# Six instead of four of sixteen scan states kept untransposed on GpSimd, with five buffers for the turned states, in a fused Mamba layer on eight cores

**Profile.** The page is one execution under the profiler, slowest core; times in us unless marked ns, Lnnn a source line. Parts: engine busy times, 40 slices in busy tenths (PEclk is TensorE's granted clock), DMA queues, the critical chain, the costliest instruction groups (busy, mean ns, idle before and its releaser), DMA issues.

```text
span 2753.8 us, 61866 instructions; the slowest of 8 cores (2693.3 to 2753.8 us)
## 1 busy us (share of the span) xinstructions
PE 2268.4 (82%) x20096; PEld 1482.2 (54%) x20096; DVE 2425.6 (88%) x1338; ACT 2080.6 (76%) x2538; POOL 1785.8 (65%) x1560
## 2 busy tenths in 40 slices
PE   2676777777788888988788888899988999999878
PEld 2354555545455555555455555566655666666533
DVE  1697999889999999999889998999989999999945
ACT  4576888768778888878678887887868887788722
POOL 0655655445767776677787776776787666676642
PEclk9898999989899999999889999987789787878777
DMA  6589999878999998999999899998988888888853
GB/s 139 96 145 167 172 166 174 142 130 145 194 190 188 199 194 172 180 179 198 193 192 180 181 189 174 200 203 175 210 160 172 165 180 181 180 175 184 164 161 100
DMA packets 1113449, 474.23 MB, mean 172 GB/s; under 512 B 1049584, under 2 KB 1049840, under 8 KB 1112944
## 3 DMA queue, kind: packets, MB, share of 16 engines
q1 hardware_dynamic: 1090640, 394.17, 77.1%
q0 software_dynamic: 22496, 76.10, 11.1%
HBM read 207.74 MB, written 57.44 MB: 96 GB/s over the span
## 4 chain that ended last, share of the span: by engine, by line
PE 31%; DVE 16%; DMA 15%; issue 15%; POOL 11%; ACT 9%; SPq 3%; DVEq 1%; ACTq 0%; POOLq 0%
DVE hb L965 15%; PE pM_t L561 10%; PE pY_t L544 4%; PE pM_t L593 4%; PE pX_b L524 3%; DMA hT_b<-hb 3%; PE pM_t L644 3%; DMA hT_a<-hb 3%; PE pX_a L524 3%; POOL CD L1059 3%; DMA hT_d<-hb 2%; DMA xres<-x 2%; POOL hb L1078 2%; SPq L353 2%; ACT dA_c L823 2%
## 5 line engine op out<-in xcount | busy, mean ns | idle before, releaser
L1078 POOL TENSOR_TENSOR hb<-hb,Cbc 128x1024 bf16<-128x1024 bf16 x256 | 544.1, 2125 | 111.8 <-DVE hb L965 82.1
L965 DVE TENSOR_TENSOR_SCAN hb<-dA_a,carry,pX_a 128x1024 bf16<-128x1024 f32 x192 | 447.0, 2328 | 45.3 <-DMA hT_a<-hb 34.3
L965 DVE TENSOR_TENSOR_SCAN hb<-dA_b,carry,pX_b 128x1024 bf16<-128x1024 f32 x192 | 448.6, 2337 | 34.7 <-ACT dA_b L823 19.7
L965 DVE TENSOR_TENSOR_SCAN hb<-dA_c,carry,pX_a 128x1024 bf16<-128x1024 f32 x192 | 447.8, 2332 | 30.3 <-PE pX_a L524 15.5
L965 DVE TENSOR_TENSOR_SCAN hb<-dA_d,carry,pX_b 128x1024 bf16<-128x1024 f32 x192 | 446.5, 2325 | 9.3 <-PE pX_b L524 5.9
L561 PE MATMUL pM_t<-xnT,wx 128*128 128x512 bf16 x1024 | 300.2, 434 | 8.9 <-DMA xnT<-h_xnT 5.0
L561 PE MATMUL pM_t<-xnT,wz 128*128 128x512 bf16 x1024 | 278.4, 409 | 0.8 <-ACT ff L838 0.8
L524 PE MATMUL pX_b<-BD,dtuT_b 128*128 128x128 bf16 x2048 | 176.5, 236 | 90.5 <-DVE hb L965 89.7
L524 PE MATMUL pX_a<-BD,dtuT_b 128*128 128x128 bf16 x2048 | 170.5, 231 | 80.0 <-DVE hb L965 77.2
L524 PE MATMUL pX_b<-BD,dtuT_a 128*128 128x128 bf16 x2048 | 169.3, 230 | 80.9 <-DVE hb L965 80.3
L524 PE MATMUL pX_a<-BD,dtuT_a 128*128 128x128 bf16 x2048 | 165.9, 227 | 74.4 <-DVE hb L965 64.6
(11 more groups left out here) (210 smaller groups left out, 5622.2 us busy)
## 6 DMA issues: line engine op xcount, KB each, us to landing
ygt<-h_yg SPq DMA_DIRECT2D x28, 512.0 KB, 5.3
xres<-x POOLq DMA_DIRECT2D x28, 512.0 KB, 6.6
wo_a<-h_WoU SPq DMA_DIRECT2D x25, 512.0 KB, 5.2
wo_b<-h_WoU SPq DMA_DIRECT2D x25, 512.0 KB, 4.9
wo_c<-h_WoU SPq DMA_DIRECT2D x25, 512.0 KB, 4.9
wo_d<-h_WoU SPq DMA_DIRECT2D x25, 512.0 KB, 5.0
wo_e<-h_WoU SPq DMA_DIRECT2D x25, 512.0 KB, 4.8
wo_f<-h_WoU SPq DMA_DIRECT2D x25, 512.0 KB, 5.2
```

The costliest lines, as they stand in the source:

```text
L965: vector.tensor_tensor_scan(out=hb[:, hb_of(g), :], data0=dA[g % NE][:], data1=pXt[g % 2][:], initial=first, op0=ALU.mult, op1=ALU.add).th ...
L1078: gpsimd.tensor_tensor(out=h, in0=h, in1=Cbc[:, k, :], op=ALU.mult).then_inc(gH, 1)
```

**Starting point.**

| what | value |
|---|---|
| median of 3 runs | 2729.26 us (2727.89 to 2744.1) |
| profiled execution: its time, and the span of its slowest core | 2755.74 us, 2753.8 us |
| VectorE, TensorE, ScalarE, GpSimd busy | 88%, 82%, 76%, 65% |
| VectorE idle just before its scans, all scan groups | 197.6 us |
| of it ended by a DMA transpose of hb (hT_a, hT_d, hT_b, hT_c) | 38.4 + 23.1 + 17.7 + 3.2 = 82.4 us |
| of it ended by exp on ScalarE (dA_b, dA_c, dA_d, dA_a) | 21.8 + 14.5 + 2.9 + 0.4 = 39.6 us |
| DMA busy share, 800 to 2000 us | 0.95 |
| softplus pieces on ScalarE (Abs, Relu, Exp, Ln) | 70.2 + 70.3 + 67.0 + 72.9 us |

**Task.**

```python
# per batch row: xn = layernorm(x), then
proj = xn @ W_in.T                       # x_s, z (2048 each), B_s, C_s (16 each), dt (64)
x_s = silu(causal_conv4(x_s) + conv_b)
dt = softplus(dt @ W_dt.T + b_dt)
A = -exp(A_log)                          # 2048 x 16
def step(h, inp):                        # h: 2048 channels x 16 states
    dA = exp(dt_t[..., None] * A)
    h = dA * h + dt_t[..., None] * b_t[:, None, :] * u_t[..., None]
    y = einsum('bdn,bn->bd', h, c_t)
y = scan(step) + u * D
y = y * silu(z)
out = x + layernorm(xn + y @ W_out.T) * ln_g + ln_b + (xn @ CB.T) * SCB / 127 + bias
```

**Change tried.** The states 2, 5, 7, 10, 13 and 15 stay untransposed in place of 3, 7, 11 and 15, so GpSimd makes six multiplications by C in a step and ten states are turned. The turned states rotate through five buffers of hb, and a scan waits for the transpose five turned states back, not three; the carries are saved with two reductions per eight states. A kept state is met by TensorE three states later (four before). Softplus becomes one ScalarE activation. The store of the gated result moves from GpSimd's queue to SyncE's. The two row sums of the layernorms are spread over two states on ScalarE, and some loads are issued at other states.

```diff
-NT = 12
+TURNED = (0, 1, 3, 4, 6, 8, 9, 11, 12, 14)
+KEPT = (2, 5, 7, 10, 13, 15)
+NT = len(TURNED)
+NKS = len(KEPT)
...
 def hb_of(g):
-    odd = g // 4 % 2
-    if kept(g % NS):
-        return 5 + odd
-    return (3, 4, 2)[g % 4] if odd else g % 4
+    return 5 + k_count(g) % 2 if kept(g % NS) else t_count(g) % 5
...
+def yg_store(s):
+    vw, vj = divmod(s - 1, NJ)
+    sync.wait_ge(gYG, s)
+    sync.dma_start(out=h_yg[:, vj, vw * T:(vw + 1) * T], in_=sz[(s - 1) % 2][:]).then_inc(qYS[(s - 1) % 2], 16)
...
                     if n == 8 and more:
-                        tensor.wait_ge(aFR, p + 1)
+                        tensor.wait_ge(aDT, p + 1)
...
-                    if s >= 0 and n in (7, 11, 15):
-                        do_y_kept(4 * s + (n - 7) // 4)
+                    if s >= 0 and n in (5, 8, 10, 13):
+                        do_y_kept(NKS * s + KEPT.index(n - 3))
+                    if s >= 1 and n == 0:
+                        do_y_kept(NKS * s - 2)
                     if s >= 1 and n == 2:
-                        do_y_kept(4 * s - 1)
+                        do_y_kept(NKS * s - 1)
...
-                    if n == 7 and more:
+                    if n == 9 and more:
                         scalar.wait_ge(pDT, p + 1)
-                        if s >= 1:
-                            scalar.wait_ge(gYG, s)
-                        if p == 0:
-                            scalar.wait_ge(qCS, 16 * NTB)
-                        scalar.activation(out=ysb[:], in_=pM[:], func=AF.Abs, bias=bdt[:, pj:pj + 1]).then_inc(aV, 1)
-                    if n == 8 and more:
-                        if p >= 1:
-                            scalar.wait_ge(qDT[(p - 1) % 2], 16 * ((p - 1) // 2 + 1))
-                        scalar.activation(out=dtu[:], in_=pM[:], func=AF.Relu, bias=bdt[:, pj:pj + 1]).then_inc(aFR, 1)
-                    if n == 9 and more:
-                        scalar.wait_ge(aV, 2 * p + 1)
-                        scalar.activation(out=ysb[:], in_=ysb[:], func=AF.Exp, scale=-1.0).then_inc(aV, 1)
-                    if n == 10 and more:
-                        scalar.wait_ge(aV, 2 * p + 2)
-                        scalar.activation(out=dt[p % 2][:], in_=ysb[:], func=AF.Ln, bias=cns[:, 2:3]).then_inc(aDT, 1)
+                        if p >= 2:
+                            scalar.wait_ge(gDTU, p - 1)
+                        scalar.activation(out=dt[p % 2][:], in_=pM[:], func=AF.Softplus, bias=bdt[:, pj:pj + 1]).then_inc(aDT, 1)
...
@@ scan, on VectorE
-                if kept(n) and g >= 8:
-                    vector.wait_ge(pYK, g // 4 - 1)
-                if not kept(n) and tc >= 3:
-                    vector.wait_ge(qH[(tc - 3) % NH], 16 * ((tc - 3) // NH + 1))
+                if kept(n):
+                    kc = k_count(g)
+                    if kc >= 2:
+                        vector.wait_ge(pYK, kc - 1)
...
+                else:
+                    tc = t_count(g) - 5
+                    if tc >= 0:
+                        vector.wait_ge(qH[tc % NH], 16 * (tc // NH + 1))
...
@@ the order of one step on GpSimd
                 if s >= 1:
-                    times_C(4 * s - 1)
+                    times_C(NKS * s - 1)
...
+                if 0 <= s < NSTEP:
+                    times_C(NKS * s)
...
                     gpsimd.tensor_tensor(out=sz[pv % 2][:], in0=ysb[:], in1=sz[pv % 2][:], op=ALU.mult).then_inc(gYG, 1)
-                    gpsimd.wait_ge(gYG, s)
-                    gpsimd.dma_start(out=h_yg[:, vj, vw * T:(vw + 1) * T], in_=sz[pv % 2][:]).then_inc(qYS[pv % 2], 16)
...
-                if 0 <= s < NSTEP:
-                    times_C(4 * s)
...
+                if 0 <= s < NSTEP:
+                    times_C(NKS * s + 1)
...
                 if 0 <= s < NSTEP:
-                    times_C(4 * s + 1)
...
+                    times_C(NKS * s + 2)
...
-                    gpsimd.tensor_tensor(out=dt[p % 2][:], in0=dt[p % 2][:], in1=dtu[:], op=ALU.add).then_inc(gDT, 1)
...
                 if 0 <= s < NSTEP:
-                    times_C(4 * s + 2)
+                    times_C(NKS * s + 3)
...
+                if 0 <= s < NSTEP:
+                    times_C(NKS * s + 4)
                 if t2 is not None:
                     gpsimd.wait_ge(aR2, 2 * t2 + 2)
```

More of the change, by code:

```diff
@@ L21 @@
 NG = NSTEP * NS
-NB = NG // 4
-NT = 12
+TURNED = (0, 1, 3, 4, 6, 8, 9, 11, 12, 14)
+KEPT = (2, 5, 7, 10, 13, 15)
+NT = len(TURNED)
+NKS = len(KEPT)
 NH = 4
@@ L56, in build_nc @@
     h_xnT = dscr("h_xnT", [128, NK, L], BF16)
-    h_C = dscr("h_C", [NW, 4, T], BF16)
+    h_C = dscr("h_C", [NW, NKS, T], BF16)
     h_yg = dscr("h_yg", [128, NJ, L], BF16)
@@ L74, in build_nc @@
             "pX", "pY", "pYK", "pXS", "pCV", "pDT", "pLN", "pZ", "pOU", "pT")]
-        aC, aE, aXS, aU, aDT, aZ, aYS, aOA, aOB, aST, aRS, aSM, aS2, aR2, aSQ, aV, aFR = [sem(n) for n in (
-            "aC", "aE", "aXS", "aU", "aDT", "aZ", "aYS", "aOA", "aOB", "aST", "aRS", "aSM", "aS2", "aR2", "aSQ", "aV", "aFR")]
+        aC, aE, aXS, aU, aDT, aZ, aYS, aOA, aOB, aST, aRS, aSM, aS2, aR2, aSQ = [sem(n) for n in (
+            "aC", "aE", "aXS", "aU", "aDT", "aZ", "aYS", "aOA", "aOB", "aST", "aRS", "aSM", "aS2", "aR2", "aSQ")]
         vC, vS, vK, vTI, vXN, vBD, vR, vT2, vO, vM = [sem(n) for n in (
             "vC", "vS", "vK", "vTI", "vXN", "vBD", "vR", "vT2", "vO", "vM")]
-        gK, gHU, gDT, gDTU, gYG, gTI, gXN, gR, gT2, gO, gSEQ, gXB, gFF, gLN, gDD, gCD, gH, gKC = [sem(n) for n in (
-            "gK", "gHU", "gDT", "gDTU", "gYG", "gTI", "gXN", "gR", "gT2", "gO", "gSEQ", "gXB", "gFF", "gLN", "gDD", "gCD", "gH", "gKC")]
+        gK, gHU, gDTU, gYG, gTI, gXN, gR, gT2, gO, gSEQ, gXB, gFF, gLN, gDD, gCD, gH, gKC = [sem(n) for n in (
+            "gK", "gHU", "gDTU", "gYG", "gTI", "gXN", "gR", "gT2", "gO", "gSEQ", "gXB", "gFF", "gLN", "gDD", "gCD", "gH", "gKC")]
         qC, qCW, qWS, qXL, qLN, qWx, qWz = [sem(n) for n in (
@@ L127, in build_nc @@
         CD = sb("CD", [128, NT, NTB, 128], BF16)
-        Cbc = sb("Cbc", [128, 4, T], BF16)
+        Cbc = sb("Cbc", [128, NKS, T], BF16)
         xs = sb("xs", [128, T + 4], F32R)
@@ L144, in build_nc @@
         ysb = sb("ysb", [128, T], F32)
-        Cev = ysb[0:4, 0:64].bitcast(BF16)
+        Cev = ysb[0:NKS, 0:64].bitcast(BF16)
         ygt = sb("ygt", [128, NJ, 128], BF16)
@@ L192, in kept, with k_count @@
         def kept(n):
-            return n % 4 == 3
+            return n in KEPT
         def t_count(g):
-            s, n = divmod(g, NS)
-            return NT * s + 3 * (n // 4) + n % 4
+            return NT * (g // NS) + TURNED.index(g % NS)
+        def k_count(g):
+            return NKS * (g // NS) + KEPT.index(g % NS)
         def hb_of(g):
-            odd = g // 4 % 2
-            if kept(g % NS):
-                return 5 + odd
-            return (3, 4, 2)[g % 4] if odd else g % 4
+            return 5 + k_count(g) % 2 if kept(g % NS) else t_count(g) % 5
         def carry_of(g):
[L210 to L213, removed]
+            c = g // NS % NJ * NS + g % NS // 8 * 8
+            return c + 5 + k_count(g) % 3 if kept(g % NS) else c + t_count(g) % 5
         NOQ = (NW - 1) * NJ
@@ L262, in wo_units @@
             return [6 * e + r for r in range(6)] if q // 2 % 2 == 0 else [11 - 6 * e - r for r in range(6)]
-        def crowded(s):
-            return s // NJ + 1 < NW and s % NJ >= NJ - 2
         def o_half(q):
@@ L330, in cbc_load @@
                 if w >= 1:
-                    sync.wait_ge(gH, 4 * (NJ * w - 1) + k + 1)
+                    sync.wait_ge(gH, NKS * (NJ * w - 1) + k + 1)
                 src = h_C[w, k:k + 1, :].to_broadcast([128, T])
@@ L376, in wz_load @@
                     sync.dma_start(out=wz[:], in_=h_Wz[p % NJ].rearrange("p (k c) -> p k c", c=128)).then_inc(qWzl, 16)
-            for k in range(4):
+            for k in range(NKS):
                 cbc_load(0, k)
@@ L398, in _ @@
                         turn_h(16 * s + n)
[L399 to L409, removed]
+                    if s >= 0 and j == NJ - 1 and w + 1 < NW and n in (8, 11, 14):
+                        cbc_load(w + 1, (n - 8) // 3)
+                    if s >= 1 and j == 0 and n in (1, 3, 6):
+                        cbc_load(w, {1: 3, 3: 4, 6: 5}[n])
+                    if q is not None and q % 2 == 1 and n in (0, 2, 4, 6, 8, 10):
+                        wo_load(6 + 3 * (q - 1) + n // 2)
                     if s == NJ - 1 and n in (5, 7, 9, 11, 13, 15):
                         wo_load((n - 5) // 2)
-                    if q is not None and q % 2 == 0 and n == (7 if j == 0 else 1):
+                    if q is not None and q % 2 == 0 and n == (9 if j == 0 else 1):
                         t = q // 2
@@ L436, in _ @@
                         sync.dma_start(out=h_xnT[:, :, tok(i)], in_=xnTt[:]).then_inc(qXS[1], 16)
+                    if n == 7 and s >= 1:
+                        yg_store(s)
                     if n == 3:
@@ L464, in _ @@
```

(100 more changed lines are left out.)

16 lines of the change are left out of this document (7 added, 9 removed).

**Forecast.** VectorE, busy 88% of the span, was taken to bound the kernel, with only idle time to win. 70 (transposes) + 15 (exp) + 10 (X) - 40 (GpSimd's delays) = 55 us saved, forecast 2675 us, range 2600 to 2745.

**Outcome.** Slower: a run takes 2.7% more time than it did.

The changed kernel takes 2804.78 us (2797.41 to 2823.65, 4 runs) against 2736.68 us for the kernel before in the same comparison (2727.89 to 2761.84, 4 runs). The ratio is 1.027, 95% interval 1.0195 to 1.0346: slower by 2.7%. The profiled execution has spans of 2782.9 to 2801.1 us.

The account below looks back on a forecast made before the run.

Parts of the forecast that it names:

- Where the delays fall: GpSimd, every second step from the second window: layernorm chain behind state 13, some 2.4 us later; state 15, xres load, states 2, 5 later.
- How large they are: TensorE holds X back by 1 us and then 2.3 us, about 3.4 us in each of 24 pairs of steps, 80 us.
- That half of the delay hides in idle time that was there: Of the 80 us by which TensorE holds X back, about half hides in earlier idle time, leaving 40 us as loss.
- 70 us from fewer transposes and five buffers: VectorE's idle time ended by DMA transposes freeing hb, 82.4 us: some 70 us goes with ten transposes a step, not twelve.
- 15 us less waiting for exp on ScalarE: ScalarE is relieved by the single Softplus activation; its 39.6 us of waits lose perhaps 15 us.
- TensorE gets a little less work: TensorE's work shrinks a little with the change; no size given for the work itself.
- 10 us less waiting for X: VectorE's waits for TensorE's X shrink by some 10 us.
- its unfavourable branch: ScalarE: if Softplus shares no table with exp, two more loads a step at 1.283 us return 164 us; still relieved.
- GpSimd's sum binds nothing, its order does: GpSimd's busy sum grows by about 100 us to some 70% without binding; the order of its operations binds.
- The way to the other side: GpSimd's delays don't hide, reach 5 us a pair, 120 us; ScalarE gains little: about 2765 us. Slower by over 1%: 0.17.

**Why the prediction was wrong: the delays on GpSimd were found but sized at half, and the idle time they were to hide in was counted as won.**

The forecast was 2675 us (2600 to 2745), a gain of 2%; the kernel lost 2.7%. **The main cause** is that in every second step (the odd steps) from the second window on, GpSimd's multiplications of kept states 15 and 2 stand behind the final layernorm chain and behind the wait for the load of xres, and after the change both are over too late for TensorE. TensorE then holds back the input term X of the next scans, and VectorE idles. Three things made it late: the chain starts behind one more multiplication, TensorE needs state 2 ahead of the X of state 7 (before: state 3, ahead of the X of state 9), and the load of xres takes 9.5 us to land instead of 6.6, because the change also moved six loads of output weights next to it.

TensorE's wait for GpSimd rose from 33.3 to 179.4 us, and idle time before scans in the odd steps from 79.4 to 174.1 us. With the load of xres cut to 8 columns the ratio to the kernel before fell from 1.027 to 0.9973, with the chain's operations cut as well to 0.9686. The kernel before with the same two cuts is at 0.9724, level within the intervals, so the whole loss is what these two cost more after the change. Most of that hangs on the moved loads: with them alone put back, and all else changed, the ratio is 1.0054.

**Where the delays fall: right.** The prediction walked GpSimd's order through and named the chain now standing behind state 13, some 2.4 us later, then state 15, the load of xres, and states 2 and 5 late. The trace shows the chain 2.5 us later and scans late at state 4 (after state 15), 7 (after state 2) and 10 (after state 5). One reading in it was off: TensorE met state 15 three states later in the kernel before too, so that one isn't wanted sooner.

**How large they are: the step that failed.** The prediction had TensorE hold X back by 1 us and 2.3 us, 3.4 us a pair of steps, 80 us in 24 pairs. Measured was 42.4 / 24 = 1.8 us at state 4, 71.2 / 24 = 3.0 us at state 7, 34.3 / 24 = 1.4 us at state 10, and 18.3 us in all at state 5: 166 us, or 6.9 us a pair. The term that was mis-sized most is the one behind the wait for xres. The prediction took its durations from the trace of before, where the load of xres lands in 6.6 us. But the same change issues loads of output weights, 512 KB each, at states 0 and 2 of the same step, and the landing took 9.5 us. With these loads alone put back, the landing took 6.5 us, the idle time at state 7 went from 71.2 to 19.0 us and the four stalls together to 102.5 us, 4.3 us a pair. The forecast left the moved transfers out of its sum.

**That half of the delay hides in idle time that was there: counted twice.** At these four states the odd steps of the kernel before idled 38.7 + 2.8 + 0 + 5.9 = 47.4 us, so 47 of the 166 us did fall where idle time already was. But 34.3 us of it, at state 4, were waits for transposes, and the sum had those among its 70 us won; idle time can't be won and hide a delay as well. At state 4 the kernel before idled 38.7 us, mostly ended by transposes, and the changed kernel 42.4 us, ended by TensorE: the releaser changed, the idle time didn't.

**70 us from fewer transposes and five buffers: the wait went, the time followed in part.** The waits for transposes fell from 82.4 to 0.4 us, more than forecast. But those at state 4 of the odd steps gave nothing back, as GpSimd's chain held the next scan as long. They were no cost of the transposes alone: with the load of xres cut to 8 columns and the chain's operations cut to 8 columns, the kernel before lost 36.6 us of its 38.7 us there, with twelve transposes a step as ever. In the first window, with no chain and no load of xres, the time between first scans of windows 1 and 2 fell from 631.0 to 624.9 us only. Leaving out the wait of the very first scan, waits for transposes of 40.6 us went there, but those for X rose from 11.7 to 40.5 us and those for exp from 4.6 to 8.2 us.

**15 us less waiting for exp on ScalarE: about right.** Leaving out the very first scan, the waits fell from 39.6 to 21.5 us; with it, whose 15.0 us were put down to exp only after the change, to 36.5 us.

**TensorE gets a little less work: right; 10 us less waiting for X: wrong.** TensorE's busy time fell from 2268.4 to 2203.2 us. But the waits for X rose from 71.8 to 218.2 us. Most of that is the delay through GpSimd; a smaller part is TensorE's own order, for the matmuls of kept state 5 now stand between the X of states 9 and 10 with six projection matmuls. With the short load and the short chain, state 10 still idles about 15 us in each kind of step, where the kernel before with the same cuts idles 3 to 4 us.

**The sum, as measured.** Waits for transposes were 82 us less and those for exp 3 us less, those for X 146 us more: 61 us more idle time before scans, where the forecast had 55 us less. The medians differ by 68 us.

**Softplus: as its unfavourable branch said.** It shares no table with exp; the table loads rose from 67 + 64 to 131 + 64 + 64 beside those of the start, 128 x 1.283 = 164 us. It isn't what the loss is made of: with Exp in its place, ScalarE had 175 us less to do and the ratio was 1.018 (1.0107 to 1.0252), which isn't separated from 1.027 (1.0195 to 1.0346). The Trainium skill (ScalarE: Activation LUTs, What ACT_TABLE_LOAD costs) gives 1283 ns for the load and 1380 ns of drain for every switch. The trace agrees with the first and shows no second; exp, load, Softplus, load and exp follow each other with gaps of 0.02 us or less:

```profile
2195.63 1.14 ACT L836 ACTIVATE dA_b<-dt_a,A_neg 128x1024 f32<-128x1024 bf16 x1
...
2196.78 1.28 ACT L872 ACT_TABLE_LOAD   x1
...
2198.08 1.11 ACT L872 ACTIVATE dt_b<-pM_t,bdt 128x1024 bf16<-128x1024 f32 x1
...
2199.21 1.28 ACT L836 ACT_TABLE_LOAD   x1
...
2200.50 1.15 ACT L836 ACTIVATE dA_c<-dt_a,A_neg 128x1024 f32<-128x1024 bf16 x1
```

**GpSimd's sum binds nothing, its order does: right.** Its busy time rose from 1785.8 to 1878.4 us, 67% of the span. With state 2 multiplied ahead of the two operations that need xres, and no work taken away, the ratio fell from 1.027 to 1.0071, and the idle time at state 7 from 71.2 to 4.7 us. The Trainium skill (PSUM — Partial Sum Buffer, Engine vs sequencer instructions) says that the queues of ScalarE, VectorE and GpSimd are strict FIFO and that matmuls start in program order. The trace agrees: in the step at 1247 us GpSimd stood 3.82 us at the wait for xres with state 2 already scanned, and TensorE's X stood behind the matmul of the kept state.

**The way to the other side** that the prediction named was that the delays don't hide, add up also in the first step of a pair and reach 5 us a pair, 2765 us. The delays did pass 5 us a pair, but none of it came from the first steps (the even ones), whose idle time before scans fell from 39.1 to 17.6 us.

What stays open: how much of the idle time at state 4 before came from the load of xres and how much from the chain, since the two were cut together there; how the loss that stays with the six loads put back splits between the chain's later start and TensorE's earlier need of state 2; which of the six moved loads slows the load of xres, and by what; and whether the table loads cost some tenths of a per cent.

**What to carry to other kernels.**

Where an in-order engine sits between a producer and an in-order consumer, list for each handover the time at which it can be ready behind everything that stands ahead of it, waits for loads included, and the time at which the consumer needs it. Use the durations of transfers as the new schedule will have them, and add those that the same change moves beside them. Idle time put down to one releaser isn't a gain until the next one to come is known, and it can't also be where a new delay hides: 40 us went from transposes to TensorE here without a change in time. Making the same cut in the kernel before shows whether the change brought a cost or only renamed it. Here it showed both: the load and the chain already cost 2.8% before the change, and 5.8 points of the ratio after it.

**What was unexpected of the hardware.**

A load of 128 x 8 floats, 4 KB, issued by GpSimd right behind a store of 512 KB in the same queue took 6.2 us to land, against 9.5 us for 512 KB in the same place. With the chain's operations cut as well it took 3.6 us in the changed kernel, but 6.1 us in the kernel before. Its size alone didn't set its landing time. And the median landing of the 512 KB load went from 6.5 to 9.5 us by where another queue issued six loads of the same size, the nearest of them within three microseconds of it (1251.25 and 1254.71 against 1252.11 us in the step shown).
